# Attention in units of two score tiles, unrolled, with the normalisation on GpSimd

## What was changed

The pair loops are unrolled, and the work goes in 32 units of two score tiles: both tiles' scores, then the transposes of both tiles of two units before. `attend` runs in one piece. Scores have four PSUM banks, probabilities six buffers, folded weights four, queries two, raw weights three. The folds of pairs 1 and 2 stand in the first two units, and those of later pairs stand three pairs ahead, spread over two units: `fold_r` and `fold_f` in the last unit of a pair, `fold_a` and `fold_b` in the first unit of the next. `fold_f` is one matmul against a block-diagonal weight, with one copy in place of two. GpSimd normalises in place of VectorE. Some buffers of later stages now share memory with others. Lines of the diff that only rename or re-index are cut.

```diff
--- before.py
+++ after.py
@@ -30,11 +30,15 @@
 EP = E // 2
 NP = EP + 1
 W1COLS = 2 * 2 * (R + HK)
-W2COLS = DC + 2 * DIM
+W2COLS = 2 * DC + 2 * DIM
 W3COLS = 2 * (DC + DIM)
 GU = NC * 2 * P
 FW = GU + DIM
 RING = 4
+AHEAD = 3
+UNITS = 2 * B
+SLOTS = 3
+PROBS = 6
 CI, CC, CS, CZ = 0, P, P + NL * DC, P + 2 * NL * DC
 CONSTS = CZ + E
 TAKEN = -3.0e38
@@ -76,20 +80,21 @@
...
-        raw_r = sb("raw_r", [QH, W1COLS])
-        raw_a = sb("raw_a", [P, W2COLS])
-        raw_b = sb("raw_b", [P, W3COLS])
+        ffn_raw = [sb(f"ffn_raw{i}", [P, FW]) for i in range(RING)]
+        raw_r = [ffn_raw[i][0:QH, :] for i in range(SLOTS)]
+        raw_a = [sb(f"raw_a{i}", [P, W2COLS]) for i in range(SLOTS)]
+        raw_b = [sb(f"raw_b{i}", [P, W3COLS]) for i in range(SLOTS)]
         rT = sb("rT", [P, HK])
-        foldF = sb("foldF", [P, 2, DC])
-        A_hi = sb("A_hi", [P, NC, P], F32R)
-        A_lo = sb("A_lo", [P, NC, P], F32R)
+        foldF = sb("foldF", [P, 2 * DC])
+        A_hi = [sb(f"A_hi{i}", [P, NC, P], F32R) for i in range(AHEAD + 1)]
+        A_lo = [sb(f"A_lo{i}", [P, NC, P], F32R) for i in range(AHEAD + 1)]
         Bout_hi = sb("Bout_hi", [P, HP, DIM], F32R)
         Bout_lo = sb("Bout_lo", [P, HP, DIM], F32R)
...
-        Q = [sb(f"Q{h}", [P, TOK], F32R) for h in range(2)]
+        Q = [[sb(f"Q{i}{h}", [P, TOK], F32R) for h in range(2)] for i in range(2)]
         nmax = sb("nmax", [P, TILES])
         rsum = sb("rsum", [P, TILES])
         rinv = sb("rinv", [P, TILES])
-        prob = [sb(f"prob{i}", [P, L]) for i in range(4)]
+        prob = [sb(f"prob{i}", [P, L]) for i in range(PROBS)]
         probT = [[sb(f"probT{b}{h}", [P, NL, S]) for h in range(2)] for b in range(B)]
...
-        in_hi = [sb(f"in_hi{i}", [P, TOK], F32R) for i in range(2)]
-        in_lo = [sb(f"in_lo{i}", [P, TOK], F32R) for i in range(2)]
-        outT = sb("outT", [P, NC, TOK])
-        fin = sb("fin", [P, NT, DIM])
+        in_hi, in_lo = Q[0], Q[1]
+        outT = g1_prod[:, :, :].rearrange("p t d -> p (t d)").rearrange("p (c n) -> p c n", c=NC)
+        fin = normed
...
-        out_bank, t_bank = (5, 6, 7, 5), (0, 1, 6, 7)
+        T_BANK, CTX_BANK, Q_BANK = 4, 6, 7
+        out_at = ((7, 0), (7, DIM), (1, 0), (7, 0))
+        t_bank = (0, 2, 6, 7)
         tail_gate_bank, tail_up_bank = (0, 4), (2, 5)
-        key_bank = (0, 4)
+        key_bank = (4, 5)
         ln2_groups = (range(0, NS), range(NS, NS + 1), range(NS + 1, NT))
...
+        def unit_of(k):
+
+            return k // UNITS, k % UNITS // 2, k % 2
+
+        def fold_bank(f):
+
+            return CTX_BANK if f < AHEAD else Q_BANK
+
+        def made_by(f):
+
+            return 16 * (f // SLOTS + 1)
+
+        ALL = UNITS * HP
...
+            def load_r(f):
+                if f >= SLOTS:
+                    sp.wait_ge(s["rT_made"], f - SLOTS + 1)
+                sp.dma_start(raw_r[f % SLOTS][:, :], w_fold_r[f, :, :]).then_inc(raw_r_loaded[f % SLOTS], 16)
...
+            for f in range(1, SLOTS):
+                load_r(f)
+                load_a(f)
+                load_b(f)
+            for f in range(SLOTS, HP):
+                load_r(f)
+                load_a(f)
+                load_b(f)
+                if f == SLOTS:
+                    sp.dma_start(gain_raw[:, :], gains).then_inc(s["small_loaded"], 16)
+                    sp.dma_start(gate_raw[:, :, :], gate_w).then_inc(s["small_loaded"], 16)
+                    sp.dma_start(g1[:, :], shared_gate1).then_inc(s["small_loaded"], 16)
+            sp.wait_ge(s["rT_made"], HP)
             for q in range(RING):
                 sp.dma_start(ffn_raw[q][:, :], dyn(wf_r, q)).then_inc(ffn_loaded[q], 16)
-            with sp.Fori(1, HP) as t:
-
-                sp.wait_ge(s["rT_made"], t)
-                load_r(t)
-                sp.wait_ge(s["A_made"], t)
-                load_a(t)
-                sp.wait_ge(s["B_made"], t)
-                load_b(t)
...
+            def normalise(n):
+
+                pool.wait_ge(s["inv_made"], n + 1)
+                nc.gpsimd.tensor_scalar(prob[n % PROBS][:, :], prob[n % PROBS][:, :],
+                                        rinv[:, n % TILES:n % TILES + 1], None, mult).then_inc(s["normalised"], 1)
+
+            for n in range(2 * ALL):
+                normalise(n)
+                if n == 2 * TILES:
+                    pool.wait_ge(s["small_loaded"], 48)
+                    pool.wait_ge(s["gate_hi"], 1)
+                    combine(gate_hl[:, :, 1, :], gate_raw[:, :, :], gate_hl[:, :, 0, :].bitcast(F32),
...
+            def exponentials(n):
+
+                act.wait_ge(s["max_made"], n + 1)
+                if n >= PROBS:
+                    act.wait_ge(s["transposed"], n - PROBS + 1)
+                i = n % TILES
+                nc.scalar.activation(prob[n % PROBS][:, :], bank[n % 4][:, :], ACT.Exp, bias=nmax[:, i:i + 1],
                                      accum_out=rsum[:, i:i + 1]).then_inc(s["exp_made"], 1)
...
+            for k in range(ALL):
+                t, u = k // UNITS, k % UNITS
+                if u == 1 and t:
+                    copy_ctx(t - 1, 0)
+                if u == 3 and t:
+                    copy_ctx(t - 1, 1)
+                if u == 2 and t + 1 < HP:
+                    q_hi(t + 1, 0)
+                    q_hi(t + 1, 1)
+                if k == UNITS + 2:
+                    act.wait_ge(s["small_loaded"], 48)
+                    copy(gate_hl[:, :, 0, :], gate_raw[:, :, :], "gate_hi")
+                    nc.scalar.activation(gain[:, :], gain_raw[:, :], ACT.Tanh).then_inc(s["gain_done"], 1)
+                exponentials(2 * k)
+                if k >= 2:
+                    copy_probT(2 * k - 4)
+                exponentials(2 * k + 1)
+                if k < 2:
+                    fold_hi(k + 1)
+                    copy_B(k + 1)
+                if u == 0 and t and t - 1 + AHEAD < HP:
+                    fold_hi(t - 1 + AHEAD)
+                    copy_B(t - 1 + AHEAD)
+                if k >= 2:
+                    copy_probT(2 * k - 3)
+                if t == HP - 1 and u < 3:
+                    first_weights_hi(u)
+                    if u:
+                        make_pick(u, u)
...
+            def copy_rT(f):
+                hold("rT_made", f + 1)
+                v.tensor_copy(rT[:, :], bank[fold_bank(f)][:, 0:HK]).then_inc(s["rT_copied"], 1)
+
+            def copy_F(f):
+                hold("F_made", f + 1)
+                v.tensor_copy(foldF[:, :], bank[fold_bank(f)][:, HK:HK + 2 * DC]).then_inc(s["F_copied"], 1)
...
-            def normalise(t, i):
-                hold("inv_made", t * TILES + i + 1)
-                v.tensor_scalar(prob[i % 4][:, :], prob[i % 4][:, :], rinv[:, i:i + 1], None,
-                                ALU.mult).then_inc(s["normalised"], 1)
...
+            for k in range(ALL):
+                t, u = k // UNITS, k % UNITS
+                folds = t + AHEAD < HP
+                row_max(2 * k)
+                if u == 3 and folds:
+                    copy_rT(t + AHEAD)
+                if k < 2:
+                    copy_rT(k + 1)
+                row_max(2 * k + 1)
+                if k < 2:
+                    copy_F(k + 1)
+                if u == 1 and t:
+                    ctx_split_lo(t - 1, 0)
+                if u == 3 and t:
+                    ctx_split_lo(t - 1, 1)
+                if u == 2 and t + 1 < HP:
+                    q_lo(t + 1, 0)
+                    q_lo(t + 1, 1)
+                invert(2 * k)
+                if k < 2:
+                    fold_lo(k + 1)
+                    B_split_lo(k + 1)
+                if u == 0 and t and t - 1 + AHEAD < HP:
+                    fold_lo(t - 1 + AHEAD)
+                    B_split_lo(t - 1 + AHEAD)
+                invert(2 * k + 1)
+                if u == 3 and folds:
+                    copy_F(t + AHEAD)
             ctx_split_lo(HP - 1, 0)
-            normalise(HP - 1, TILES - 1)
...
+            def fold_f(f):
+
+                hold("rT_copied", f + 1)
+                pe.wait_ge(raw_a_loaded[f % SLOTS], made_by(f))
+                mm(bank[fold_bank(f)][:, HK:HK + 2 * DC], rT[:, :], raw_a[f % SLOTS][:, 0:2 * DC],
+                   start=True, stop=True).then_inc(s["F_made"], 1)
+
+            def fold_a(f):
+
+                hold("F_copied", f + 1)
                 for h in range(2):
                     for c in range(NC):
-                        at = DC + h * DIM + c * P
-                        last = mm(bank[6][:, c * P + h * DC:c * P + (h + 1) * DC], raw_a[:, at:at + P],
-                                  foldF[:, h, :], start=True, stop=True)
+                        at = 2 * DC + h * DIM + c * P
+                        last = mm(bank[fold_bank(f)][:, c * P + h * DC:c * P + (h + 1) * DC],
+                                  raw_a[f % SLOTS][:, at:at + P], foldF[:, h * DC:(h + 1) * DC], start=True, stop=True)
                 last.then_inc(s["A_made"], 1)
 
```

(204 more changed lines are left out.)

204 lines of the change are left out of this document (72 added, 132 removed).

## The program it belongs to

```python
B, S, L = (2, 256, 512)   # batches, query rows, context rows; 16 heads, DC = 64
q_hk = (hidden_q @ Wq.T).reshape(b, s, H, K)
q_big = jnp.einsum('bshk,hkq->bshq', q_hk, w_kc_q)
kv_rope = kv_c * cos[None] + _rotate_half(kv_c) * sin[None]
q_r = jnp.einsum('bshq,hqr->bhsr', q_big, W_qr)
k_r = jnp.einsum('bld,hdr->bhlr', kv_rope, W_kr)
scores = jnp.einsum('bhsr,bhlr->bhsl', q_r, k_r)
attn = jax.nn.softmax(scores, axis=-1)
ctx_c = jnp.einsum('bhsl,bld->bhsd', attn, kv_rope)
ctx_lat = jnp.einsum('bhsd,hkd->bshk', ctx_c, w_kc_kv)
out = ctx_lat.reshape(b, s, H * K) @ Wo.T
...
x = x + jnp.tanh(g_xattn[0]) * out
x = x + jnp.tanh(g_ffn[0]) * ffn(layernorm(x))   # 64 experts, top 8, and a shared one
```

## Where the time went without the edit

| what | us |
|---|---|
| median of 3 runs (309.31 to 309.63) | 309.47 |
| span of the profiled execution | 306.8 |
| TensorE (PE) matmuls busy | 293.5 (96%) |
| VectorE (DVE) busy | 235.7 (77%) |
| ScalarE (ACT) busy | 158.9 (52%) |
| GpSimd (POOL) busy | 68.4 (22%) |

### One profiled run, no edit

How to read it: one execution, slowest core, us unless ns; L and a number is a source line. 1 busy time by engine, 2 the same in 40 slices (tenths; PEclk the granted TensorE clock), 3 DMA queues, 4 the chain that set the end, 5 groups by cost and what they waited for, 6 DMA issues and landing times.

```text
span 306.8 us, 5386 instructions
## 1 busy us (share of the span) xinstructions
PE 293.5 (96%) x1674; PEld 223.6 (73%) x1674; DVE 235.7 (77%) x485; ACT 158.9 (52%) x341; POOL 68.4 (22%) x48
## 2 busy tenths in 40 slices
PE   2898999999999999999999999999999999999994
PEld 2756766667676666677899678888888888888883
DVE  2678878788787878776667987778878788878783
ACT  2458777777777868788537323333223333223311
POOL 0800000000000000024120244434444433444400
PEclk9999999999999999999999999999999999999999
DMA  7932121212120300003110454444554544553101
GB/s 238 329 91 83 41 83 38 81 38 81 37 83 9 110 0 0 0 0 105 51 53 1 116 175 150 152 153 154 163 165 140 161 158 151 166 171 120 37 0 68
DMA packets 14427, 30.33 MB, mean 99 GB/s; under 512 B 2192, under 2 KB 2960, under 8 KB 14416
## 3 DMA queue, kind: packets, MB, share of 16 engines
q1 hardware_dynamic: 14416, 30.19, 32.0%
HBM read 29.52 MB, written 0.66 MB: 98 GB/s over the span
## 4 chain that ended last, share of the span: by engine, by line
PE 88%; DVE 5%; DMA 2%; ACT 2%; POOL 1%; issue 1%; SPq 1%; DVEq 0%; ACTq 0%; POOLq 0%
PE bank L934 29%; PE bank L985 14%; PE bank L852 10%; PE bank L840 9%; PE bank L832 7%; PE bank L833 4%; PE bank L794 4%; PE bank L870 3%; DMA ctx_sb<-in_ctx 2%; PE bank L771 2%; DVE nmax L553 1%; PE bank L752 1%; PE bank L782 1%; ACT prob L329 1%; DVE in_hi L694 1%
## 5 line engine op out<-in xcount | busy, mean ns | idle before, releaser
L252 POOL TENSOR_TENSOR ffn_lo<-ffn_raw,ffn_hi 128x768 fp32r<-128x768 f32 x33 | 61.5, 1863 | 205.9 <-ACT ffn_hi L287 205.9
L424 ACT ACTIVATE probT<-bank 128x512 f32<-128x512 f32 x32 | 19.1, 598 | 80.3 <-PE bank L934 80.3
L329 ACT ACTIVATE prob<-bank,nmax 128x512 f32<-128x512 f32 x64 | 44.1, 689 | 30.3 <-DVE nmax L553 30.1
L934 PE MATMUL bank<-nT_hi,ffn_hi 128*128 128x512 f32 (+1 forms) x144 | 54.5, 378 | 0.0
L934 PE MATMUL bank<-nT_lo,ffn_hi 128*128 128x512 f32 (+1 forms) x144 | 54.2, 376 | 0.0
L934 PE MATMUL bank<-nT_hi,ffn_lo 128*128 128x512 f32 (+1 forms) x144 | 54.2, 376 | 0.0
L553 DVE TENSOR_REDUCE nmax<-bank 128x1 f32<-128x512 f32 x64 | 44.0, 688 | 12.9 <-PE bank L833 11.1
L689 DVE TENSOR_TENSOR prob<-probT 128x512 f32<-128x512 f32 x29 | 45.4, 1566 | 2.1
L840 PE MATMUL bank<-con,prob 128*128 128x128 f32 x256 | 38.8, 274 | 1.0 <-DVE prob L562 1.0
L840 PEld LDWEIGHTS bank<-con,prob 128*128 128x128 f32 x256 | 31.0, 140 | 10.5 <-issue 1.5
L287 ACT ACTIVATE probT<-bank 128x512 f32<-128x512 f32 x64 | 37.8, 590 | 1.1 <-PE bank L840 1.1
(11 more groups left out here) (119 smaller groups left out, 402.5 us busy)
## 6 DMA issues: line engine op xcount, KB each, us to landing
ffn_raw<-in_w_experts SPq DMA_DIRECT2D x33, 384.0 KB, 3.5
probT<-routed SPq DMA_DIRECT2D x60, 128.0 KB, 2.9
raw_b<-in_w_fold_b SPq DMA_DIRECT2D x8, 320.0 KB, 3.1
raw_r<-in_w_fold_r SPq DMA_DIRECT2D x8, 288.0 KB, 2.9
raw_a<-in_w_fold_a SPq DMA_DIRECT2D x8, 288.0 KB, 2.9
x_sb<-in_x SPq DMA_DIRECT2D x2, 256.0 KB, 4.6
result<-fin SPq DMA_DIRECT2D x4, 128.0 KB, 1.8
con<-in_consts SPq DMA_DIRECT2D x1, 352.0 KB, 5.4
```

Of the source, the lines that this page charges most:

```text
L252: nc.gpsimd.tensor_tensor(ffn_lo[slot][:, :], ffn_raw[slot][:, :], ffn_hi[slot][:, :].bitcast(F32), ALU.subtract).then_inc(s["w_lo"], 1)
L329: nc.scalar.activation(prob[i % 4][:, :], bank[i % 2][:, :], ACT.Exp, bias=nmax[:, i:i + 1], accum_out=rsum[:, i:i + 1]).then_inc(s["exp_m ...
L934: last = mm(dst[:, cols], w, y[:, c, cols], start=(n == 0), stop=(n == 3 * NC - 1))
```

## On the chip

Slower: a run takes 0.7% more time than it did.

The changed kernel took 311.51 us in the median of 4 runs (309.90 to 312.63), the kernel before 309.39 (308.90 to 309.63). The ratio is 1.007, with a 95% interval of 1.0039 to 1.0102: 0.7% slower, where 303 us had been forecast. The profiled execution is the shortest of the four (309.90 us, span 307.9); it is also the only one that had the full TensorE clock throughout. The other three had a mean granted clock of 0.987, 0.994 and 0.983 over the span and took 312.63, 311.42 and 311.60 us.

What follows compares the result with a forecast made beforehand. TensorE was taken to bound attention. From 309.5 us, minus 8 for eight pairs, plus 1 at the start and 1 at fold_a, gave 303.5, less perhaps half a microsecond: 303 us, range 298 to 309.

Steps and rivals of the forecast that it cites:

- TensorE paces: In attention, TensorE is busy for all of a 15 us stretch, VectorE for 12.0 and ScalarE for 11.6.
- fewer switches save about 1 us a pair: On TensorE in attention, fewer switches between kinds of matmul save about 1.0 us a pair, 8 us over eight.
- scores and transposes of two tiles in a row: On TensorE in each pair, doing scores and transposes in twos saves perhaps 0.2 us.
- `fold_f` as a single matmul: On TensorE in each pair, a single fold_f saves 0.2 us.
- whole attends as a saving by themselves: On TensorE, whole attends drop two switches a pair, some 0.3 us each, saving 0.6 to 0.7 us.
- additional buffers buy nothing by themselves: In attention, where TensorE sets the pace, more buffers gain nothing by themselves.
- 1 us for the start: At the start of attention, folds of pairs 1 and 2 wait for VectorE and ScalarE, giving back about 1 us.
- the wait at `fold_a`: Its copy waits behind the second tile's invert: up to 1 us in each of five pairs, likeliest 1 us in all.
- the end of attention as unchanged: The end of attention, and so the expert steps, were taken as unchanged.
- The strongest way to the other side: GpSimd's normalisation paces tiles at about 2.05 us and delays the end of attention: 312 us; chance of any slower result 0.14.
- the estimated 1.25: GpSimd's normalisation of 512 columns in attention takes 1.25 us, within the 2.02 us a tile has.

Runs made afterwards that it cites:

- the one whose idle time was gathered into one gap of 1.78 us: Changed kernel with old order at attention's end, foldF copied before the second reciprocal, second unit's scores before the first fold's waits: 309.05 us, ratio 0.9987.
- ten runs of one kernel: Changed kernel with only the end of attention put back in the order of the kernel before: 309.77 us, ratio 1.0017.

## Afterwards

### Why the prediction was wrong

**The main cause.** The forecast was 309.5 - 8 + 1 + 1 us: eight pairs that save 1 us each on TensorE, 1 us given back at the start of attention, 1 us given back at one fold step (`fold_a`) of five pairs, nothing at the end. The saving shows, 0.97 us in a steady pair, but the changed kernel gives back some 7.5 us in three places that had been priced at 2. At the start TensorE waits for the folds (1.4 us), and in most executions its clock drops for a while (1.8 in the median): 3.2 us in place of 1. `fold_a` costs 2.4 us in place of 1, and the new order at the end of attention 1.9 us in place of nothing. With throwaway matmuls in the waits of the start, the copy ahead of `fold_a` moved forward and the old order at the end, and nothing else changed, the kernel took 306.0 us: 3.3 less than the kernel before (ratio 0.9895, 0.9881 to 0.9909) and 5.5 less than the change as made (311.5).

**Right: TensorE paces, and fewer switches save about 1 us a pair.** The forecast summed 0.6 to 0.7 us for whole attends, 0.2 for scores and transposes of two tiles in a row, and 0.2 for `fold_f` as a single matmul. Once `fold_a` no longer waited, a steady pair took 15.26 us, against 16.23 before: 0.97 saved. The split of the sum was a little off: scores and transposes of two tiles take 1.79 us together, against 2 x 0.90 us tile by tile, so that part saves nothing on TensorE; `fold_f` saves 0.23 (0.37 to 0.14 us from its start to the next), and the attends make up the rest, since not only the switch behind a half attend goes but the one ahead of it too. That every one of the eight pairs saves as much is not shown: steady pairs could be compared, the first and the last ones not.

**Incomplete: whole attends as a saving by themselves.** In the kernel before, with nothing else changed, whole attends made the pair longer, 16.66 us in place of 16.23, and the time 312.2 us (ratio 1.0083). TensorE's waits for normalised tiles grew from 1.0 to 6.3 us: the half attends had covered VectorE and ScalarE. The forecast said that additional buffers buy nothing by themselves. That may hold, but the joining pays only together with something of the rest of the change (the units of two tiles, the buffers, or GpSimd), and no run says which.

**Wrong: 1 us for the start.** The fold of a pair is a chain over TensorE, VectorE and ScalarE, and the change runs two of them in turn before there are transposes or attends to put between. In the changed kernel's trace, at the full clock, TensorE was busy for 12.53 of the 15 us from 20 to 35 us, against 13.97 before, which alone is 1.4 us. The forecast did not see what follows in most executions: the granted clock falls to 0.50 (1.2 GHz) after these gaps, for about 3 us in the traces of the kernel with the old order at the end and of the one with the normalisation back on VectorE, and for about 10 in the one whose idle time was gathered into one gap of 1.78 us. The changed kernel took 309.9 us at the full clock and 311.4 to 312.6 at a mean clock of 0.983 to 0.994. Nine filler matmuls held the clock at 0.998 to 1.000 in twelve runs and brought the median to 309.7 us, 1.8 less. "TensorE: Matmul & The Clock Gate" in the Trainium skill, Part 1 (The HAM clock gate), says that the rate follows how busy the array has been recently and knows two levels; the traces here agree (1.00 and 0.50). Its section "A second HAM failure mode" tells of a kernel whose array idled briefly but often between groups of matmuls and whose clock went back and forth. Here several gaps of 0.7 us and less, close together, were followed by one drop in each of two variants' traces and by none in the changed kernel's own, so these gaps do not bring it about each time.

**Wrong size: the wait at `fold_a`.** The forecast allowed up to 1 us in each of five pairs and counted 1 us in all. On VectorE the copy of `foldF`, which `fold_a` reads, stood behind a reciprocal that waits for the unit's second exponential, and `fold_a` waited for it in every one of the five. Moved one instruction forward, it gave back 0.43 us in a steady pair (15.69 to 15.26) and 0.68 at the first of the five, 2.4 us together. The trace lists less idle time than that, 0.16 us in a steady pair and 0.41 at the first: the distance from start to start shows the full price.

**Wrong: the end of attention as unchanged.** The diff changes the order there, and the forecast priced it at nothing without a reason. The change put 18 projection matmuls of a later tile ahead of the last transposes; behind these stand the last projections of tiles 0 and 1, on which the first residual and the second layer norm hang. The 18 filled time that was no longer empty, for GpSimd had finished its last tile at 143.7 us, and the attend ahead of those matmuls ended at 145.6. From that attend's start to the first residual it took 5.99 us, and 4.06 with the old order, 1.9 less. With the old order at the end alone the kernel took 307.9 to 308.4 us in the three runs at the full clock, some 1.8 us less than the changed kernel's one such run, 309.9.

**The strongest way to the other side named the wrong engine.** The forecast put a slower outcome on GpSimd, at 312 us, and its own range (298 to 309) left that time out. The number came close by chance. GpSimd took 1.56 us a tile, more than the estimated 1.25 and much more than VectorE's 0.48, yet no wait of TensorE ends on a tile that it normalised, and with the normalisation back on VectorE the kernel was slower, 313.3 us.

**What is left of the distance.** With the terms as measured the forecast's sum would be 309.5 - 8 + 3.2 + 2.4 + 1.9 = 309.0, and 311.5 was measured; likewise from the forecast 303 to the 306.0 of the best kernel 3 us remain. About half of that is seen: in the two pairs that have no folds, TensorE waits for ScalarE's copies of the transposed tiles. The trace lists 0.5 us each, and from the start of the eight transposes to the attend behind them it takes 1.73 us (110.75 to 112.48) where it otherwise takes 0.96 (105.07 to 106.03), so some 0.8 us each. No kernel was run that takes this away, and the rest is open; so is what the unrolling of the loops costs or saves, which no run separates. The halved clock was seen in traces of three variants at the start; that it is what lengthened the changed kernel's own slower runs is read from their mean clocks and from the run with fillers, as the changed kernel's trace is of its one run at the full clock.

### What to carry to other kernels

Where one engine is busy throughout, a saving on it comes out only as far as the other engines' chains still finish in time: before counting a removed switch, ask what it had been covering. When work is moved to the front or the end of a stage, follow each wait at those two places, because the steady part can gain while they give it back. And look at the clock of every run, not only of the profiled one: here short idle gaps close together went with a halved TensorE clock in some executions and not in others, and filling them with matmuls that compute nothing gained 1.8 us.

### What the runs showed that I had not expected

- The clock at the start was not settled by a kernel's order alone: among ten runs of one kernel, three had 1.000 and seven 0.982 to 0.994, 4.4 us between the shortest and the longest. In the kernel whose trace has one piece of idle time of 1.78 us, all of twelve runs were below the full clock (0.982 to 0.989).
- A multiplication by one value per partition takes 1.56 us for 128x512 on GpSimd, 3.05 ns an element, more per element than a subtraction of two tensors of 128x768 (1.86 us before, 2.43 ns).
- `fold_a` right behind a wait takes 1.04 us to the next start, and 0.93 us where it need not wait. So 0.1 of the 0.43 us that the wait cost a pair shows as no wait at all but in the step itself; why, no run shows.
